# Transposed features stored feature by feature, and an interaction product that reads its operands in steps of 32

## The chip, the cores and the metric

The kernel runs on one core of a Trainium2 chip. The metric is the device time of one execution in microseconds. Two runs of the kernel before gave 450.46 and 451.39 us, median 450.92 us.

## The reference, cut to what matters

A batch of 2,048 samples has one dense feature vector and 26 embedding rows of 128 numbers each. All pairs of the 27 vectors are multiplied, and the products together with the dense vector go through three layers.

```
e = stack([tbl_0[ids[:, 0]], ..., tbl_25[ids[:, 25]]], axis=1)        # 2048 x 26 x 128
all_emb = concatenate([bottom[:, None, :], e], axis=1)                # 2048 x 27 x 128
gram = einsum('bfd,bgd->bfg', all_emb, all_emb)                       # the interaction product
z = gram[:, triu_i, triu_j]                                           # 351 pairs per sample
h = concatenate([z, bottom], axis=1)                                  # 479 columns
h = maximum(h @ W_top1 + b_top1, 0)                                   # 512
h = maximum(h @ W_top2 + b_top2, 0)                                   # 256
y = h @ W_top3                                                        # 1
```

Everything is float32.

## The kernel before, in words

The batch is cut into 4 superblocks (s) of 512 samples, a superblock into 4 tiles (r) of 128 samples, and two tiles make a half (h). The 26 tables are split: 20 or 21 per tile are gathered row by row from memory by GpSimd's indirect DMAs (L265, 82 per superblock, 328 in all), and 5 or 6 small "hot" tables are kept on the chip and picked by a product with a one-hot matrix (L503, L504). GpSimd's queue issues nothing but the gathers, in the order of the tiles; ahead of a tile's gathers it waits only for the tile's indices, which ScalarE copies to idx_cur (L411) once the tile's first interaction product of the superblock before has run.

For each tile TensorE (PE) turns the gathered rows, up to four features at a time, from samples by dimensions into dimensions by samples (`transpose_rows`, L517), and ScalarE (ACT) copies them from featP into **embT** (`copy_rows`, L437); the hot features come in that orientation from the one-hot product and are copied by `copy_hot` (L427), one feature of two tiles at a time. embT has 128 partitions (dimensions), two tiles, 128 samples and 32 places for features, of which 27 are used: the features of one sample lie side by side.

The interaction product (`gram_unit`, L531) takes four samples at a time: the stationary operand is the 122 columns of the four samples' features, the moving operand their 4 x 26 columns; of the 128 x 104 product only the four diagonal blocks are of use. Four such matmuls make a unit, eight units a tile. A float32 matmul appears in the trace as two records, each with its weight load. `copy_gram` (L271) copies the four diagonal blocks of a unit from gramP to gram, the first two on ScalarE, the other two on VectorE (DVE) or ScalarE. The tower follows: gram is transposed in pairs (L554), copied to zrow, transposed again (`pairsT`, L563, which reads zrow with steps of four elements), copied to zT, and three layers run over zT (L572, L576, L583, L589). `copy_post` makes these copies.

The order is written out by hand and is the same on PE, ACT and DVE: `half(s, h, more)` puts first the units of the half's first tile with the row transposes of its second tile between them, then the units of the second tile, then the steps of the tower, between which stand the hot picks and row transposes of the next half. featP, gramP and postP have two buffers each, which step by step are filled by PE and freed by the copying engine.

Of the kernel before, what the change touches and what calls it, by code (L numbers as in the profile page):

```python
# [5 lines left out]
P = 128  # L6
BATCH = 2048
TABLES = 26
NF = TABLES + 1
# [11 lines left out]
NHOT, NCOLD = len(HOT), len(COLD)  # L21
# [10 lines left out]
Q = 4  # L32
GPR = P // Q
GU = 4
UNITS = GPR // GU
NJ = NF - 1
# [5 lines left out]
REST = NSLOT - P  # L42
REST_AT = 64
MGROUPS = [list(range(m, min(m + 4, NJ // 2))) for m in range(0, NJ // 2, 4)]
GRAM_ROWS = (Q - 1) * 32 + NJ
W1_PARTS = 4

FGROUPS = [[list(range(f, min(f + 4, 1 + len(g)))) for f in range(0, 1 + len(g), 4)] for g in GATHERED]
# [15 lines left out]
def dlrm_tower(nc, bottom, ids, hot_ids, tables, w1, b1, w2, b2, w3, out):  # L64
# [7 lines left out]
    with ExitStack() as ctx:  # L72
        def sb(name, shape, dt=F32):
            return ctx.enter_context(nc.sbuf_tensor(name, shape, dt))

        def psum(name, shape):
            return ctx.enter_context(nc.psum_tensor(name, shape, F32))

        def sem(name):
            return ctx.enter_context(nc.semaphore(name))  # L80
# [6 lines left out]
        hot_idf = sb("hot_idf", [P, NSB, HALF], F32R)  # L87
        onehot = sb("onehot", [HP, 2, PARTS, max(CUT) // PARTS, HALF], F32R)
        rowid = {c: sb(f"rowid_{c}", [HP, c]) for c in sorted(set(CUT))}
        embT = sb("embT", [P, 2, P, 32])  # L90
        botT = sb("botT", [P, 2, HALF])
        gram = sb("gram", [P, NJ, 2 * GPR])
        zrow = sb("zrow", [P, 2 * P, Q])
        zT = sb("zT", [P, 3, HALF])
# [21 lines left out]
        featP = psum("featP", [P, 2, 4, P])  # L116
        gramP = psum("gramP", [P, 2, 512])
        idsP = psum("idsP", [P, 2, 2, HALF])
        postP = psum("postP", [P, 2, 512])
# [11 lines left out]
        consts_ready = sem("consts_ready")  # L131
# [9 lines left out]
        feat_free = [sem(f"feat_free_{b}") for b in range(2)]  # L141
# [58 lines left out]
        def used(ring, s, item):  # L200

            u = ring.index(item)
            return u % 2, s * len(ring[u % 2::2]) + u // 2
# [66 lines left out]
        def copy(eng, dst, src):  # L270
            return nc.vector.tensor_copy(dst, src) if eng is nc.vector else nc.scalar.copy(dst, src)  # L271

        def copy_gram(eng, b, r, u, part):

            lo = r % 2 * GPR + GU * u
            for q in (2 * part, 2 * part + 1):
                end = min(32 * q + 32, GRAM_ROWS)
                last = copy(eng, gram[32 * q:end, :, lo:lo + GU],
                            gramP[32 * q:end, b, 0:GU * Q * NJ].rearrange(
                                "p (g c) -> p c g", g=GU)[:, q * NJ:(q + 1) * NJ, :])  # L280
            return last

        def copy_post(eng, b, kind, h, c):

            if kind == "pairs":
                for x, m in enumerate(MGROUPS[c]):
                    at, n = SLOTS.index((m, 0)), 2 * m + 2
                    op = copy(eng, zrow[:, at:at + n, :].rearrange("p n q -> p (n q)"),
                              postP[:, b, x * P:x * P + Q * n])
            elif kind == "pairsT":  # L290
                src = postP[:, b, :].rearrange("p (q k g) -> p k g q", q=Q, k=2)
                if c == 0:
                    op = copy(eng, zT[:, 0:2, :].rearrange("p k (g q) -> p k g q", q=Q), src)
                else:
                    dst = zT[:, 2, :].rearrange("p (g q) -> p g q", q=Q)
                    for k in range(2):
                        op = copy(eng, dst[REST_AT * k:REST_AT * (k + 1), :, :], src[0:REST_AT, k, :, :])
            elif kind == "y":
                op = copy(eng, yrow[0:1, :], postP[0:1, b, 0:HALF])
            else:  # L300
                for k in range(2):
                    o = 2 * c + k
                    dst = (h1T if kind == "hidden1" else h2T)[:, o, :]
                    bias = (b1_sb if kind == "hidden1" else b2_sb)[:, o:o + 1]
                    src = postP[:, b, k * HALF:(k + 1) * HALF]
                    if eng is nc.vector:
                        op = nc.vector.tensor_scalar(dst, src, bias, 0.0, ALU.add, ALU.max)  # L307
                    else:
                        op = nc.scalar.activation(dst, src, ACT.Relu, bias=bias)  # L309
            return op  # L310
# [9 lines left out]

        @block.vector
        def _(dve):
            nc.vector.memset(embT[:, :, :, NF:32], 0.0).then_inc(consts_ready, 1)
            nc.vector.memset(zrow[:, NSLOT:, :], 0.0).then_inc(consts_ready, 1)
            nc.vector.memset(gram[(Q - 1) * 32:P, :, :], 0.0).then_inc(consts_ready, 1)
            nc.vector.memset(hot_idf[:].bitcast(F32), 0.0).then_inc(idf_zero, 1)
            dve.wait_ge(ident_ready, 1)
            nc.vector.tensor_copy(perm[:], ident[:].rearrange("p (q i) -> p i q", q=Q)).then_inc(consts_ready, 1)
# [77 lines left out]
        def _(act):  # L406
# [15 lines left out]
            def copy_hot(s, h, n):  # L422

                b, k = used(FEAT, s, ("hot", h, n))
                act.wait_ge(feat_full[b], k + 1)
                for tile in range(2):
                    last = nc.scalar.copy(embT[:, tile, :, 1 + NCOLD + n], featP[:, b, tile, :])  # L427
                last.then_inc(feat_free[b], 1)

            def copy_rows(s, r, g):  # L430

                b, k = used(FEAT, s, ("rows", r, g))
                act.wait_ge(feat_full[b], k + 1)
                feats = FGROUPS[r // 2][g]
                if g == 0:
                    nc.scalar.copy(botT[:, r // 2, r % 2 * P:(r % 2 + 1) * P], featP[:, b, 0, :])
                nc.scalar.copy(embT[:, r % 2, :, feats[0]:feats[-1] + 1],  # L437
                     featP[:, b, 0:len(feats), :].rearrange("p f b -> p b f")).then_inc(feat_free[b], 1)

            def run(steps, more=False):  # L440
                for s, step in steps:
# [32 lines left out]
        def _(pe):  # L474
            for r in range(ROWS):
                pe.sem_inc(rows_used[r], 1)
            pe.wait_ge(ident_ready, 1)
            pe.wait_ge(consts_ready, 6)

            def spread_ids(s, h, v):  # L480

# [38 lines left out]
            def gram_unit(s, r, u):  # L520
                b, k = used(GRAM, s, ("gram", r, u))
                if u == 0:

                    for side in range(2):
                        its = [x for x in FEAT[side::2] if x in HOT_OF[r // 2] or x[:2] == ("rows", r)]
                        fb, fk = used(FEAT, s, its[-1])
                        pe.wait_ge(feat_free[fb], fk + 2)
                pe.wait_ge(gram_free[b], 2 * k + 2)
                for m in range(GU):
                    at = (GU * u + m) * Q  # L530
                    last = nc.tensor.matmul(gramP[0:GRAM_ROWS, b, m * Q * NJ:(m + 1) * Q * NJ],  # L531
                                            embT[:, r % 2, at:at + Q, :].rearrange("p b f -> p (b f)")[:, 0:GRAM_ROWS],
                                            embT[:, r % 2, at:at + Q, 1:NF], start=True, stop=True)
                    if u == m == 0:
                        last.then_inc(rows_used[r], 1)
                last.then_inc(gram_full[b], 1)
# [120 lines left out]
```

## Time and profile before

| | |
|---|---|
| Median of the runs | 450.92 us (450.46 to 451.39) |
| The profiled execution, its span | 448.5 us |
| PE busy | 381.0 us, 2,748 records |
| GpSimd (POOL) busy | 313.7 us |
| VectorE busy | 191.2 us |
| ScalarE busy | 187.8 us |
| Interaction product L531 | 1,024 records, mean 284 ns |

The profiled execution has no time beside its span: from its first to its last instruction it is 448.5 us, and the device times of the runs include what lies around that. Matmul records overlap their successors, so a record's duration is more than its distance from the next; how fast PE goes is read from the distance. Busy shares are averages over the whole span, and the engines' work comes in stages.

### The profile page before, as it was taken

The page shows a single profiled execution, that of the slowest core. Times are in us where ns is not written, and L with a number is a line of the kernel's source. Part 1 is how long each engine was busy: PE and PEld are TensorE (multiplying, and loading weights), DVE is VectorE, ACT ScalarE, POOL GpSimd, SP SyncE. Part 2 cuts the span into 40 slices and gives each one's busy share as a digit, 9 for nine tenths or more (in the row PEclk, how much of TensorE's full clock was granted, in tenths as well). Part 3 has the DMA queues.
Part 4 walks back from the last instruction along what each step waited for, and adds up shares of the span by engine and source line. Part 5 has one row for each costly group of instructions (what it writes and reads, how often), then busy time and mean ns, then how long its engine had stood idle before and what let it go on. Part 6 is the DMA issues. An engine that isn't in the chain of part 4 may idle for free.

```text
span 448.5 us, 7790 instructions
## 1 busy us (share of the span) xinstructions
PE 381.0 (85%) x2748; PEld 354.8 (79%) x2748; DVE 191.2 (43%) x357; ACT 187.8 (42%) x663; POOL 313.7 (70%) x336
## 2 busy tenths in 40 slices
PE   1434999995999979995999979995999979996787
PEld 0434899984999879984999879985999879986775
DVE  6552657233571527224472437315373336410221
ACT  1223484345452554335542454426442354426331
POOL 4877777777777777777777777777777777777200
PEclk9976999997999989998899989999799989999799
DMA  5442622222222222222222212212222222222000
GB/s 108 155 158 86 186 73 54 53 60 53 61 54 53 60 58 52 53 52 58 57 54 51 58 52 57 53 51 58 59 53 53 53 53 55 54 53 54 23 1 0
DMA packets 17189, 27.93 MB, mean 62 GB/s; under 512 B 8082, under 2 KB 10650, under 8 KB 17172
## 3 DMA queue, kind: packets, MB, share of 16 engines
q0 software_dynamic: 10496, 21.52, 18.9%
q1 hardware_dynamic: 6676, 6.18, 4.5%
q8 instruction: 11, 0.18, 0.2%
q14 instruction: 6, 0.05, 0.0%
HBM read 27.67 MB, written 0.01 MB: 62 GB/s over the span
## 4 chain that ended last, share of the span: by engine, by line
POOL 68%; issue 23%; PE 5%; DMA 1%; ACT 1%; POOLq 0%; DVE 0%; DVEq 0%
POOL rows L265 68%; PE gramP L531 2%; PE postP L576 1%; DMA idx_all<-ids 1%; PE postP L583 1%; DMA rows<-table,idx_cur 1%; PE postP L572 0%; PE featP L517 0%; PE postP L554 0%; ACT zrow L271 0%; POOLq L72 0%; PE postP L589 0%; PE postP L563 0%; ACT zT L271 0%; ACT idx_cur L411 0%
## 5 line engine op out<-in xcount | busy, mean ns | idle before, releaser
L265 POOL DMA_INDIRECT rows<-table,idx_cur x328 | 312.8, 954 | 103.6 <-issue 99.6
L531 PE MATMUL gramP<-embT 128*122 128x104 f32 x1024 | 129.9, 284 | 0.7
L363 DVE TENSOR_TENSOR onehot<-idsP,rowid 125x1024 fp32r<-125x1024 f32 (+1 forms) x88 | 110.0, 1292 | 47.0 <-PE featP L504 25.7
L531 PEld LDWEIGHTS gramP<-embT 128*122 128x122 f32 x1024 | 125.0, 200 | 4.1 <-ACT gram L271 2.8
L503 PE MATMUL featP<-onehot,hot_hi 125*128 125x256 f32 x376 | 100.7, 304 | 10.1 <-DVE hot_lo L339 7.9
L271 ACT COPY gram<-gramP 32x104 f32<-32x104 f32 x320 | 75.3, 235 | 48.7 <-PE gramP L531 45.7
L504 PE MATMUL featP<-onehot,hot_lo 125*128 125x256 f32 x376 | 95.6, 290 | 0.0
L517 PE MATMUL featP<-ident,rows 128*128 128x128 f32 x344 | 57.4, 289 | 44.0 <-DMA rows<-table,idx_cur 29.8
L271 DVE COPY gram<-gramP 32x104 f32<-32x104 f32 x192 | 51.4, 268 | 94.5 <-PE gramP L531 93.2
L503 PEld LDWEIGHTS featP<-onehot,hot_hi 125*128 125x128 f32 x376 | 74.9, 199 | 11.6 <-issue 9.9
L437 ACT COPY embT<-featP 128x512 f32<-128x512 f32 x96 | 53.0, 557 | 66.6 <-PE featP L517 65.9
L517 PEld LDWEIGHTS featP<-ident,rows 128*128 128x128 f32 x344 | 42.3, 149 | 48.1 <-issue 36.2
L504 PEld LDWEIGHTS featP<-onehot,hot_lo 125*128 125x128 f32 x376 | 74.9, 199 | 0.3
L427 ACT COPY embT<-featP 128x128 f32<-128x128 f32 x88 | 26.6, 409 | 73.0 <-PE featP L504 73.0
L576 PE MATMUL postP<-zT,w_sb 128*128 128x256 f32 x192 | 46.6, 379 | 0.0
L576 PEld LDWEIGHTS postP<-zT,w_sb 128*128 128x128 f32 x192 | 36.4, 190 | 5.0
L307 DVE TENSOR_SCALAR h2T<-postP,b_sb 128x256 f32<-128x256 f32 x16 | 7.0, 479 | 68.2 <-PE postP L583 68.2
L583 PE MATMUL postP<-h1T,w_sb 128*128 128x256 f32 x128 | 29.2, 380 | 0.1
L583 PEld LDWEIGHTS postP<-h1T,w_sb 128*128 128x128 f32 x128 | 23.7, 190 | 3.4 <-ACT h1T L309 0.5
L307 DVE TENSOR_SCALAR h1T<-postP,b_sb 128x256 f32<-128x256 f32 x16 | 7.0, 479 | 33.8 <-PE postP L576 33.8
L572 PE MATMUL postP<-botT,w_sb 128*128 128x256 f32 x64 | 19.2, 381 | 0.2 <-ACT zT L271 0.2
L420 ACT CAST hot_hi<-rows 125x1024 fp32r<-125x1024 f32 (+1 forms) x6 | 6.7, 1116 | 26.9 <-DMA rows<-table 26.9
(32 smaller groups left out, 141.3 us busy)
## 6 DMA issues: line engine op xcount, KB each, us to landing
rows<-table,idx_cur POOLq DMA_INDIRECT x328, 2.5
rows<-table SPq DMA_DIRECT2D x4, 500.0 KB
rows<-table SPq DMA_DIRECT2D x2, 625.0 KB
rows<-bottom SPq DMA_DIRECT2D x16, 64.0 KB, 1.8
w_sb<-w SPq DMA_DIRECT2D x1, 1024.0 KB
w_sb<-w SPq DMA_DIRECT2D x1, 512.0 KB
idx_all<-ids SPq DMA_DIRECT2D x1, 168.0 KB, 3.7
y<-yrow SPq DMA_DIRECT2D x8, 1.0 KB
```

Of the source, the lines that this page charges most:

```text
L265: nc.gpsimd.indirect_dma_start(rows[:, r, k + 1, :], None, tables[t], bass.IndirectOffsetOnAxis(ap=idx_cur[:, r, k:k + 1], axis=0),).then_ ...
L271: return nc.vector.tensor_copy(dst, src) if eng is nc.vector else nc.scalar.copy(dst, src)
L363: nc.vector.tensor_tensor(onehot[:, at % 2, k, 0:m, :], idsP[0:HP, b, at % 2, :].unsqueeze(1).to_broadcast([HP, m, HALF]), rowid[CUT[n]][: ...
L427: last = nc.scalar.copy(embT[:, tile, :, 1 + NCOLD + n], featP[:, b, tile, :])
L437: nc.scalar.copy(embT[:, r % 2, :, feats[0]:feats[-1] + 1], featP[:, b, 0:len(feats), :].rearrange("p f b -> p b f")).then_inc(feat_free[b ...
L503: nc.tensor.matmul(acc, hot_hi[n][:, k * m + c, :], columns, start=first, stop=False)
L504: lo = nc.tensor.matmul(acc, hot_lo[n][:, k * m + c, :], columns, start=False, stop=end)
L517: last = nc.tensor.transpose(featP[:, b, m, :], rows[:, r, f, :], ident[:])
L531: last = nc.tensor.matmul(gramP[0:GRAM_ROWS, b, m * Q * NJ:(m + 1) * Q * NJ], embT[:, r % 2, at:at + Q, :].rearrange("p b f -> p (b f)")[: ...
L572: nc.tensor.matmul(bank, w1_sb[:, 3, col], botT[:, h, :], start=True, stop=False)
L576: last = nc.tensor.matmul(bank, w1_sb[:, part, col], zT[:, part, :], start=False, stop=part == 2)
L583: last = nc.tensor.matmul(postP[:, b, o * HALF:(o + 1) * HALF], w2_sb[:, k, o * P:(o + 1) * P], h1T[:, k, :], start=k == 0, stop=k == H1 / ...
```

## The change

embT becomes [128, tile, 4, 32, 32]: for a tile and a quarter of its samples (32 samples), the 32 places of features, and for each feature its 32 samples side by side. The copies into it (L427, L437) write 32 samples in a row. The interaction product takes its four samples one from each quarter; both operands now step by 32 elements from one feature to the next, and the stationary operand has all 128 columns, the unused places of features with it. The copies of the fourth block take 32 partitions in place of 26, so one memset of gram is left out. The samples of a unit come in another order, which the copies after `pairsT` put right; the first of them is made as two copies.

```diff
--- before.py
+++ after.py
@@ -42,7 +42,6 @@
 REST = NSLOT - P
 REST_AT = 64
 MGROUPS = [list(range(m, min(m + 4, NJ // 2))) for m in range(0, NJ // 2, 4)]
-GRAM_ROWS = (Q - 1) * 32 + NJ
 W1_PARTS = 4
 
 FGROUPS = [[list(range(f, min(f + 4, 1 + len(g)))) for f in range(0, 1 + len(g), 4)] for g in GATHERED]
@@ -87,7 +86,7 @@
         hot_idf = sb("hot_idf", [P, NSB, HALF], F32R)
         onehot = sb("onehot", [HP, 2, PARTS, max(CUT) // PARTS, HALF], F32R)
         rowid = {c: sb(f"rowid_{c}", [HP, c]) for c in sorted(set(CUT))}
-        embT = sb("embT", [P, 2, P, 32])
+        embT = sb("embT", [P, 2, Q, 32, GPR])
         botT = sb("botT", [P, 2, HALF])
         gram = sb("gram", [P, NJ, 2 * GPR])
         zrow = sb("zrow", [P, 2 * P, Q])
@@ -274,7 +273,7 @@
 
             lo = r % 2 * GPR + GU * u
             for q in (2 * part, 2 * part + 1):
-                end = min(32 * q + 32, GRAM_ROWS)
+                end = 32 * q + 32
                 last = copy(eng, gram[32 * q:end, :, lo:lo + GU],
                             gramP[32 * q:end, b, 0:GU * Q * NJ].rearrange(
                                 "p (g c) -> p c g", g=GU)[:, q * NJ:(q + 1) * NJ, :])
@@ -288,13 +287,13 @@
                     op = copy(eng, zrow[:, at:at + n, :].rearrange("p n q -> p (n q)"),
                               postP[:, b, x * P:x * P + Q * n])
             elif kind == "pairsT":
-                src = postP[:, b, :].rearrange("p (q k g) -> p k g q", q=Q, k=2)
-                if c == 0:
-                    op = copy(eng, zT[:, 0:2, :].rearrange("p k (g q) -> p k g q", q=Q), src)
-                else:
-                    dst = zT[:, 2, :].rearrange("p (g q) -> p g q", q=Q)
-                    for k in range(2):
-                        op = copy(eng, dst[REST_AT * k:REST_AT * (k + 1), :, :], src[0:REST_AT, k, :, :])
+                src = postP[:, b, :].rearrange("p (q k t g) -> p k t q g", q=Q, k=2, t=2)
+                for k in range(2):
+                    if c == 0:
+                        op = copy(eng, zT[:, k, :].rearrange("p (t q g) -> p t q g", t=2, q=Q), src[:, k, :, :, :])
+                    else:
+                        dst = zT[:, 2, :].rearrange("p (t q g) -> p t q g", t=2, q=Q)
+                        op = copy(eng, dst[REST_AT * k:REST_AT * (k + 1), :, :, :], src[0:REST_AT, k, :, :, :])
             elif kind == "y":
                 op = copy(eng, yrow[0:1, :], postP[0:1, b, 0:HALF])
             else:
@@ -320,9 +319,8 @@
 
         @block.vector
         def _(dve):
-            nc.vector.memset(embT[:, :, :, NF:32], 0.0).then_inc(consts_ready, 1)
+            nc.vector.memset(embT[:, :, :, NF:32, :].rearrange("p t q f g -> p (t q) f g"), 0.0).then_inc(consts_ready, 1)
             nc.vector.memset(zrow[:, NSLOT:, :], 0.0).then_inc(consts_ready, 1)
-            nc.vector.memset(gram[(Q - 1) * 32:P, :, :], 0.0).then_inc(consts_ready, 1)
             nc.vector.memset(hot_idf[:].bitcast(F32), 0.0).then_inc(idf_zero, 1)
             dve.wait_ge(ident_ready, 1)
             nc.vector.tensor_copy(perm[:], ident[:].rearrange("p (q i) -> p i q", q=Q)).then_inc(consts_ready, 1)
@@ -424,7 +422,8 @@
                 b, k = used(FEAT, s, ("hot", h, n))
                 act.wait_ge(feat_full[b], k + 1)
                 for tile in range(2):
-                    last = nc.scalar.copy(embT[:, tile, :, 1 + NCOLD + n], featP[:, b, tile, :])
+                    last = nc.scalar.copy(embT[:, tile, :, 1 + NCOLD + n, :],
+                                          featP[:, b, tile, :].rearrange("p (q g) -> p q g", q=Q))
                 last.then_inc(feat_free[b], 1)
 
             def copy_rows(s, r, g):
@@ -434,8 +433,9 @@
                 feats = FGROUPS[r // 2][g]
                 if g == 0:
                     nc.scalar.copy(botT[:, r // 2, r % 2 * P:(r % 2 + 1) * P], featP[:, b, 0, :])
-                nc.scalar.copy(embT[:, r % 2, :, feats[0]:feats[-1] + 1],
-                     featP[:, b, 0:len(feats), :].rearrange("p f b -> p b f")).then_inc(feat_free[b], 1)
+                nc.scalar.copy(embT[:, r % 2, :, feats[0]:feats[-1] + 1, :],
+                               featP[:, b, 0:len(feats), :].rearrange("p f (q g) -> p q f g", q=Q)
+                               ).then_inc(feat_free[b], 1)
 
             def run(steps, more=False):
                 for s, step in steps:
@@ -475,7 +475,7 @@
             for r in range(ROWS):
                 pe.sem_inc(rows_used[r], 1)
             pe.wait_ge(ident_ready, 1)
-            pe.wait_ge(consts_ready, 6)
+            pe.wait_ge(consts_ready, 5)
 
             def spread_ids(s, h, v):
 
@@ -527,10 +527,10 @@
                         pe.wait_ge(feat_free[fb], fk + 2)
                 pe.wait_ge(gram_free[b], 2 * k + 2)
                 for m in range(GU):
-                    at = (GU * u + m) * Q
-                    last = nc.tensor.matmul(gramP[0:GRAM_ROWS, b, m * Q * NJ:(m + 1) * Q * NJ],
-                                            embT[:, r % 2, at:at + Q, :].rearrange("p b f -> p (b f)")[:, 0:GRAM_ROWS],
-                                            embT[:, r % 2, at:at + Q, 1:NF], start=True, stop=True)
+                    at = GU * u + m
+                    last = nc.tensor.matmul(gramP[:, b, m * Q * NJ:(m + 1) * Q * NJ],
+                                            embT[:, r % 2, :, :, at].rearrange("p q f -> p (q f)"),
+                                            embT[:, r % 2, :, 1:NF, at], start=True, stop=True)
                     if u == m == 0:
                         last.then_inc(rows_used[r], 1)
                 last.then_inc(gram_full[b], 1)
```

## Rows read from the trace of the kernel before

**Rows 1.** Page of the profile, its head: span, busy time and share of each engine.

```profile
span 448.5 us, 7790 instructions
...
PE 381.0 (85%) x2748; PEld 354.8 (79%) x2748; DVE 191.2 (43%) x357; ACT 187.8 (42%) x663; POOL 313.7 (70%) x336
```

**Rows 2.** The chain that ended last, shares of the span by engine.

```profile
POOL 68%; issue 23%; PE 5%; DMA 1%; ACT 1%; POOLq 0%; DVE 0%; DVEq 0%
```

**Rows 3.** Costliest groups; busy, mean ns of one, idle before and its releaser.

```profile
L265 POOL DMA_INDIRECT rows<-table,idx_cur x328 | 312.8, 954 | 103.6 <-issue 99.6
```

**Rows 4.** Stretches between gather deadlines: length, busy time of each engine, PEclk, DMA.

```profile
110.30:161.00 50.70, 48.12 (x354) 45.14 (x354) 23.36 (x44) 22.79 (x83) 38.43 (x41) 0.96 0.22 57
161.00:212.50 51.50, 45.38 (x333) 42.50 (x333) 21.47 (x42) 22.30 (x81) 38.78 (x42) 0.94 0.21 55
...
sum 357.20, PE 324.72 PEld 304.36 DVE 150.89 ACT 158.62 POOL 269.94; mean PE 46.39 PEld 43.48 DVE 21.56 ACT 22.66 POOL 38.56
```

**Rows 5.** Time line of PE, 300 to 350 us: start, length, record, idle before.

```profile
304.96 0.60 PE L517 MATMUL featP<-ident,rows 128*128 128x128 f32 x4
...
314.98 1.11 PE L517 MATMUL featP<-ident,rows 128*128 128x128 f32 x4 [3.56 <-DMA rows<-table,idx_cur]
...
334.91 0.65 PE L563 MATMUL postP<-ident,zrow 128*128 128x128 f32 x4
```

**Rows 6.** Time line of all engines from 417 us to the end.

```profile
417.24 1.11 PE L517 MATMUL featP<-ident,rows 128*128 128x128 f32 x4 [3.55 <-DMA rows<-table,idx_cur]
...
418.14 1.82 PE L531 MATMUL gramP<-embT 128*122 128x104 f32 x8
...
420.00 0.48 ACT L271 COPY gram<-gramP 32x104 f32<-32x104 f32 x2 [1.03 <-PE gramP L531]
420.00 0.55 DVE L271 COPY gram<-gramP 32x104 f32<-32x104 f32 x2 [5.73 <-PE gramP L531]
420.19 8.42 PE L531 MATMUL gramP<-embT 128*122 128x104 f32 x72
...
432.80 1.22 ACT L271 COPY zT<-postP 128x512 f32<-128x512 f32 x3 [0.90 <-PE postP L563]
...
433.43 0.70 PE L572 MATMUL postP<-botT,w_sb 128*128 128x256 f32 x2 [0.20 <-ACT zT L271]
...
433.97 1.46 PE L576 MATMUL postP<-zT,w_sb 128*128 128x256 f32 x6
```

**Rows 7.** Stretches of the end: length, busy time, records, granted clock.

```profile
418.20:419.90 1.70, 1.70 (x10) 1.70 (x10) 0.00 (x0) 0.58 (x1) 0.00 (x0) 0.50 0.14 39
421.00:428.00 7.00, 7.00 (x65) 7.00 (x65) 4.00 (x15) 3.52 (x15) 0.00 (x0) 0.99 0.00 0
```

**Rows 8.** Instructions of line L563: duration in ns, min/median/max.

```profile
L563 PEld LDWEIGHTS postP<-ident,zrow x64: 195/209/217, 78.5 to 432.8; 128*128 128x128 f32 x64
L563 PE MATMUL postP<-ident,zrow x64: 280/283/357, 78.6 to 433.0; 128*128 128x128 f32 x64
```

**Rows 9.** Instructions of line L517: duration in ns, min/median/max.

```profile
L517 PEld LDWEIGHTS featP<-ident,rows x344: 137/141/265, 39.2 to 419.8; 128*128 128x128 f32 x172
L517 PE MATMUL featP<-ident,rows x344: 270/273/473, 39.2 to 420.0; 128*128 128x128 f32 x172
```

**Rows 10.** Groups of copies by line and shape: busy, mean ns of one.

```profile
L437 ACT COPY embT<-featP 128x512 f32<-128x512 f32 x80 | 47.4, 592 | 66.4 <-PE featP L517 65.9
...
L427 ACT COPY embT<-featP 128x128 f32<-128x128 f32 x88 | 26.6, 409 | 73.0 <-PE featP L504 73.0
...
L271 ACT COPY zT<-postP 128x512 f32<-128x512 f32 x8 | 4.7, 586 | 0.9 <-PE postP L563 0.9
L436 ACT COPY botT<-featP 128x128 f32<-128x128 f32 x16 | 4.6, 286 | 1.0 <-PE featP L517 0.8
...
L437 ACT COPY embT<-featP 128x256 f32<-128x256 f32 x8 | 3.1, 383 | 0.1
...
L328 DVE COPY perm<-ident 128x128 f32<-128x128 f32 x1 | 0.2, 163 | 0.0
```

## The prediction

> **What bounds the kernel now.** I read the page's head and its shares first, then the chain of waits, then the stretches between gathers, and last the time line of the end. The head [rows 1] makes PE look like the limit: 85% busy against POOL's 70%. The chain [rows 2] says otherwise: 68% of the span hangs on POOL and 23% on "issue", PE has 5%. The group behind it [rows 3] is one line: 328 indirect gathers, 312.8 us busy plus 103.6 us idle before them, nearly all "issue". That is 416.4 us of a 448.5 us span, one gather each 1.27 us, and nothing between them waits for another engine after the start. So up to about 417 us POOL's queue is the clock of the kernel, and everything else only has to keep up.
>
> PE keeps up narrowly. Between gather deadlines [rows 4] it is busy 48.12 of 50.70 us in one kind of half and 45.38 of 51.50 us in the other, so 2.6 and 6.1 us are free, and 32.5 us over the seven halves. The time line shows the free time as waits of the row transposes for gathers, 3.56 us ahead of one tile's last large group [rows 5], 3.55 us ahead of the very last one [rows 6]. The end [rows 6] is PE's own: after the last gather it transposes, does 8 and then 72 records of the interaction product, then the tower; 31 us in all, in which PE and the copies alternate.
>
> **The change, part by part.**
>
> *The interaction product (L531), the part that can cost.* 512 matmuls make 1,024 records, 128 in each half of a superblock, 80 after the last gather. Now they read runs of 26 or 122 neighbours; changed, each element, of the stationary and of the moving side, lies 32 elements (128 bytes) from the one before, and the stationary has 128 columns instead of 122. In the steady end stretch 65 records take 7.00 us, 108 ns each [rows 7]. No L531 record of before shows the new reading, so I bound it.
> - Below: 108 ns. A gain is excluded, since as many columns stream and 6 more are loaded; those 6 are worth 108 x 6/122 = 5 ns at most.
> - Nearest row: the transposes of zrow (L563) load a stationary of 128 float32 elements 16 bytes apart. Their loads have a median of 209 ns [rows 8], against 141 ns for the row transposes (L517), whose stationary is contiguous [rows 9]. Spacing is what counts, as load and stream overlap: four L563 records take 0.65 us, four L517 records 0.60 us [rows 5]. Less the last record's own length (283 and 273 ns, the medians of rows 8 and 9) and divided by 3 that is 122 and 109 ns. So a load of 128 scattered elements fits into 122 ns.
> - Above: ScalarE's copy of a hot feature writes 128 elements 128 bytes apart in 409 ns, the same size written side by side takes 286 ns [rows 10]: 0.96 ns more per element, 123 ns per 128. Added to a load, 108 + 123 + 5 = 236 ns.
> - Between: VectorE's copy to perm reads 128 elements 128 bytes apart in 163 ns, overhead included [rows 10]. So a read at this very step costs 1.27 ns per element at most there.
>
> I take 122 ns: same engine, same operand side, same type, and a read, where ScalarE's row is a write. The moving side at the same 122/128 = 0.95 ns per element needs 104 x 0.95 = 99 ns and hides under the load, if each element is read once per record.
>
> The Trainium skill speaks against the change here: "Advanced Engine Details and Errata", section Memory Cachelines, says that an SBUF line holds 16 bytes and that an access pattern which goes to another line with each access is penalised. Rows 8 and 9 agree (209 against 141 ns). [...]
>
> *What 14 ns does.* Per half 128 x 14 ns = 1.8 us more on PE, less than the 2.6 us free in the tighter half: before 417 us it costs nothing, the cover being the waits for the gathers. That cover is gone at (2.6 + 6.1) us / 256 = 34 ns per record, a spacing of 142 ns. From there all further time is paid. In the end nothing covers: 72 x 14 ns = 1.0 us. The 8 records before them ran at the half clock after a 3.55 us idle (1.82 us, granted clock 0.50 [rows 6, 7]); I add 0.1 us, between nothing and the same 13% of 1.82. The gram copies behind each unit (0.48 us on ACT, 0.55 us on DVE for two [rows 6]) stay under a unit's 8 x 122 = 0.98 us; the last quarter's 32 partitions for 26 change no row length.
>
> *The hot and row copies on ScalarE (L427, L437).* The 88 hot copies write side by side now: 409 towards 286 ns, 88 x 123 = 10.8 us off ACT [rows 10]. ACT is not on the path: no hot copy stands after the last gather, and before it a PE that is early only waits for gathers longer. Worth 0. The large row copies wrote runs of four; 592 ns against 586 ns for the zT copy that writes its 512 in order [rows 10]: 0, and in the end 72 records wait behind a unit of the earlier tile anyway.
>
> *The zT copies (L271).* One copy of 128x512 becomes two of 128x256, four per half in place of three. 586 ns becomes 2 x 383 ns, by the 128x256 copy [rows 10]: +0.18 us. It is on the end's path: the first product of the tower (L572) starts as the copies go [rows 6] and needs the buffer that they free. Where halves overlap, start steps lie beside it. +0.2 us.
>
> *Start.* One memset of gram less on VectorE, the embT memset the same size: both long before PE's first transposes, and PE waits for gathers later; 0. No DMA or queue is moved, no wait is added; one count of a start semaphore goes from 6 to 5.
>
> **Sum.** 1.0 + 0.1 + 0.2 = +1.3 us on the profiled span of 448.5, that is 449.8; the median of the runs lies 2.4 us above that span, so 450.9 + 1.3 = **452.2 us**. At 108 ns it would be 451.1, at 142 ns 450.9 + 72 x 0.034 + 0.5 = 453.9.
>
> **The rivals.** Above 142 ns PE takes POOL's place. The price is then 1.024 us per ns and record, less the 32.5 us that are free, less the slow starts that vanish with the idle: the last one shows four transposes in 1.11 instead of 0.60 us and eight records in 1.82 instead of 8 x 0.108 us and a tail, say 1.0 [rows 5 to 7], 1.3 us, four times (one per superblock, [rows 5] has the third), 5.2 us.
> 1. *The moving side reads every element twice.* A float32 record spends two clocks on each column: six records of 256 columns in the tower take 1.46 us [rows 6], at most 243 ns each, where 256 clocks at 2.4 GHz are 107 ns and 512 clocks 213 ns. If the pattern is walked twice and a column is not held, L531 needs 208 reads x 0.95 = 198 ns, 90 more than now: 450.9 + 92 - 32.5 - 5.2 = 505 us, slower. It sits in L531's stream and decides from 142 ns. For it: nothing before shows a scattered moving operand. Against: a column held for its two clocks needs one read, which is what I take as the likelier of the two.
> 2. *The scatter adds to the load instead of hiding in it.* 209 - 141 = 68 ns on top of a contiguous load, 108 + 68 + 5 = 181 ns: 450.9 + 75 - 32.5 - 5.2 = 488 us. For it: the load durations differ by that. Against: the spacing differs only by 13 ns.
> 3. *PE reads at 128 bytes as badly as ScalarE writes.* 236 ns: 450.9 + 131 - 32.5 - 5.2 = 544 us. For it: the step is 128 bytes as here, not 16. Against: the perm row, a read, is under it.
> 4. *The lighter ScalarE makes it faster.* At most what PE waits for it; with 10.8 us less the gathers' 416 us still stand. Over 2%, 9 us, would need a third of the end.
>
> **How the numbers follow.** Forecast (spacing 108 to 142 ns) 0.62, rival 1 0.17, rival 2 0.11, rival 3 and dearer 0.08, rival 4 0.02. The forecast's own range is 450.2 to 454. The whole range goes up to the two nearer rivals: 450.2 to 506, which leaves out rival 3, rival 4 and the edges. Faster by over 2% 0.02, within 2% 0.62, slower 0.36; 2% (9 us) is about what a measurement of this kernel can tell from no change.
>
> **What would show it.** Right: L531's loads near 209 ns and a unit of eight near 0.98 us in the end stretch; waits of L517 for gathers shorter by about 1.8 us a half but still there; the chain still two thirds POOL; L427 near 290 ns and no shift from it; 72 records in about 9.4 us. Wrong: loads or streams of L531 above 142 ns, no waits of PE for gathers, a chain made of L531, and POOL waiting for idx_cur or done long before the end.

## The result and the profile after

The changed kernel takes **557.75 us** (556.56 and 558.95) against 450.92 us: a ratio of 1.236 with a 95% interval of 1.228 to 1.244. The forecast was 452.2 us, the range went to 506 us. The change made the kernel slower by nearly a quarter.

The page of the changed kernel: its span, the busy time of the engines, PE's busy share and its granted clock in tenths over 40 slices, and the chain of waits by engine and by line.

```profile
span 554.7 us, 7797 instructions
...
PE 517.8 (93%) x2748; PEld 496.2 (89%) x2748; DVE 190.1 (34%) x356; ACT 187.4 (34%) x671; POOL 313.1 (56%) x336
...
PE   0519999999999999999999999999999999999987
...
PEclk9859867999599976999589985999779995999769
...
PE 90%; DMA 5%; SPq 2%; ACT 1%; issue 1%; DVE 1%; DVEq 0%
PE gramP L531 46%; PE featP L503 9%; PE featP L504 8%; PE postP L576 7%; PE featP L517 6%; PE postP L583 5%; DMA rows<-table 5%; PE postP L572 3%; PE postP L554 2%; PE postP L589 1%; PE postP L563 1%; SPq L217 1%; PE idsP L486 1%; DVE h2T L306 1%; ACT embT L425 1%
```

The chain has changed hands. Before, it was POOL's [rows 2]; now PE has 90% of it, and the interaction product alone 46%. PE's busy time grew from 381.0 us [rows 1] to 517.8 us, by 136.8 us, and its idle time shrank from 448.5 - 381.0 = 67.5 us to 554.7 - 517.8 = 36.9 us, by 30.6 us. The difference, 106.2 us, is what the span grew by. The clock row has fives and sevens inside the steady part, where PE is busy without a break.

The interaction product of the kernel before, and then the groups of the changed kernel, by line and shape (busy time, mean ns of one, idle time before and what ended it):

```profile
L531 PE MATMUL gramP<-embT 128*122 128x104 f32 x1024 | 129.9, 284 | 0.7
```

```profile
L264 POOL DMA_INDIRECT rows<-table,idx_cur x328 | 312.3, 952 | 114.9 <-issue 99.0 <-ACT idx_cur L409 15.8
L531 PE MATMUL gramP<-embT 128*128 128x104 f32 x1024 | 265.6, 434 | 0.0
L531 PEld LDWEIGHTS gramP<-embT 128*128 128x128 f32 x1024 | 258.1, 345 | 0.5 <-issue 0.4
...
L436 ACT COPY embT<-featP 128x512 f32<-128x512 f32 x80 | 47.5, 594 | 38.3 <-PE featP L517 37.4
...
L425 ACT COPY embT<-featP 128x128 f32<-128x128 f32 x88 | 19.0, 269 | 78.8 <-PE featP L504 78.8
...
L270 ACT COPY zT<-postP 128x256 f32<-128x256 f32 x16 | 5.2, 375 | 1.3 <-PE postP L563 0.9
```

POOL's gathers cost what they did [rows 3] and now wait longer for indices: 15.8 us for idx_cur, where before they waited 4.0 us, once. ScalarE copies idx_cur only after PE has used the tile before. L531 has 265.6 us in place of 129.9. The hot copies (L425, once L427) became cheaper, 269 ns for 409 [rows 10]; the large row copies did not, 594 for 592.

The end of the time line, which answers to [rows 6], and two stretches of it, which answer to [rows 7]:

```profile
506.08 2.18 PE L531 MATMUL gramP<-embT 128*128 128x104 f32 x8
...
515.71 18.11 PE L531 MATMUL gramP<-embT 128*128 128x104 f32 x72
...
539.02 1.28 ACT L270 COPY zT<-postP 128x256 f32<-128x256 f32 x4 [0.90 <-PE postP L563]
```

```profile
516.00:520.00 4.00, 4.00 (x18) 4.00 (x17) 0.84 (x4) 1.08 (x5) 0.00 (x0) 1.00 0.00 0
524.00:528.00 4.00, 4.00 (x18) 4.00 (x18) 1.10 (x5) 0.97 (x5) 0.00 (x0) 0.50 0.00 0
```

The 72 records of the interaction product took 8.42 us before and take 18.11 us now, 252 ns each. The two stretches show how much of this is PE's clock: none. With a granted clock of 1.00 there are 18 records in 4.00 us, and with a clock of 0.50 there are 18 as well. So PE's clock does not set the distance of these records (runs 1 to 3 below show that the reading of the operands does). It matters to what comes after them.

### The profile page after: what moved, and what is told of

Same layout as the page of the kernel before. It is cut to its first block, busy times and chain, and to the rows that moved or that the text cites. A ratio compares the mean times of both kernels' runs of the same rounds, so it can differ in the third digit from the quotient of the medians.

```text
span 554.7 us, 7797 instructions
## 1 busy us (share of the span) xinstructions
PE 517.8 (93%) x2748; PEld 496.2 (89%) x2748; DVE 190.1 (34%) x356; ACT 187.4 (34%) x671; POOL 313.1 (56%) x336
## 4 chain that ended last, share of the span: by engine, by line
PE 90%; DMA 5%; SPq 2%; ACT 1%; issue 1%; DVE 1%; DVEq 0%
PE gramP L531 46%; PE featP L503 9%; PE featP L504 8%; PE postP L576 7%; PE featP L517 6%; PE postP L583 5%; DMA rows<-table 5%; PE postP L572 3%; PE postP L554 2%; PE postP L589 1%; PE postP L563 1%; SPq L217 1%; PE idsP L486 1%; DVE h2T L306 1%; ACT embT L425 1%
## 5 line engine op out<-in xcount | busy, mean ns | idle before, releaser
L531 PE MATMUL gramP<-embT 128*128 128x104 f32 x1024 | 265.6, 434 | 0.0
L531 PEld LDWEIGHTS gramP<-embT 128*128 128x128 f32 x1024 | 258.1, 345 | 0.5 <-issue 0.4
L503 PE MATMUL featP<-onehot,hot_hi 125*128 125x256 f32 x376 | 107.0, 317 | 11.7 <-DVE hot_lo L337 9.4
L504 PE MATMUL featP<-onehot,hot_lo 125*128 125x256 f32 x376 | 100.9, 301 | 0.0
L503 PEld LDWEIGHTS featP<-onehot,hot_hi 125*128 125x128 f32 x376 | 80.0, 213 | 13.0 <-issue 11.8
L504 PEld LDWEIGHTS featP<-onehot,hot_lo 125*128 125x128 f32 x376 | 79.7, 212 | 0.3
L517 PE MATMUL featP<-ident,rows 128*128 128x128 f32 x344 | 54.5, 278 | 13.7 <-ACT embT L425 13.5
L517 PEld LDWEIGHTS featP<-ident,rows 128*128 128x128 f32 x344 | 47.6, 157 | 16.1 <-issue 13.8
L425 ACT COPY embT<-featP 128x128 f32<-128x128 f32 x88 | 19.0, 269 | 78.8 <-PE featP L504 78.8
L554 PE MATMUL postP<-perm,gram 128*128 128x128 f32 x104 | 16.4, 292 | 0.7 <-issue 0.7
```

Source lines behind the costliest of these rows:

```text
L503: nc.tensor.matmul(acc, hot_hi[n][:, k * m + c, :], columns, start=first, stop=False)
L504: lo = nc.tensor.matmul(acc, hot_lo[n][:, k * m + c, :], columns, start=False, stop=end)
L517: last = nc.tensor.transpose(featP[:, b, m, :], rows[:, r, f, :], ident[:])
L531: last = nc.tensor.matmul(gramP[:, b, m * Q * NJ:(m + 1) * Q * NJ], embT[:, r % 2, :, :, at].rearrange("p q f -> p (q f)"), embT[:, r % 2, ...
L554: last = nc.tensor.transpose(postP[:, b, x * P:(x + 1) * P], gram[:, 2 * m:2 * m + 2, :].rearrange("p j g -> p (j g)"), perm[:].rearrange( ...
```

## The experiments

All distances below are medians of the distances between the starts of successive records of a line, read from the trace. A reader finds them from a row as (length - a record's own length) / (count - 1). The diffs are shortened. The names in them: `steps_w`, `steps_x` are the two operands of the changed kernel; `row_w`, `row_x` are 128 and 104 elements side by side in the same tile of embT. Runs 1 and 10 were executed ten times each, the others once; the thirteen executions of the kernel before beside run 10 lie between 449.08 and 452.37 us.

**1. The layout without the steps.**

```diff
-  matmul(acc, steps_w, steps_x)
+  matmul(acc, row_w, row_x)
```

> The changed kernel with its new layout and all its new copies, but the interaction product reads 128 and 104 neighbouring elements of the same tile for its two operands (so its products are not those of the reference; nothing else differs). All theories put the loss into the reading of the product's operands, so all expect L531's records about 112 ns apart (108 ns plus six more columns to load) and about 451 us, 450 to 454. If the time stays over 460 us, the layout's copies or something else of the change has a share and all of them are wrong.

Measured: 451.65 us against 451.62 us, ratio 0.9996 (0.9984 to 1.0007), records 112 ns apart. From its page, busy times, chain and interaction product:

```profile
PE 384.4 (85%) x2748; PEld 358.9 (80%) x2748; DVE 190.0 (42%) x356; ACT 184.0 (41%) x671; POOL 314.4 (70%) x336
...
POOL 68%; issue 23%; PE 6%; DMA 1%; ACT 1%; POOLq 0%; DVE 0%; DVEq 0%
...
L537 PE MATMUL gramP<-embT 128*128 128x104 f32 x1024 | 134.9, 291 | 0.1
```

The chain is POOL's again. So the new layout, its copies on ScalarE, the fourth zT copy and the missing memset cost nothing together. The whole loss is in the two operands of L531.

**2 and 3. One operand at a time.**

```diff
-  matmul(acc, steps_w, steps_x)
+  matmul(acc, steps_w, row_x)      # 2
+  matmul(acc, row_w, steps_x)      # 3
```

> Only the stationary operand steps by 32 elements; the moving one is 104 neighbours (products not those of the reference). Theory L, the scattered load is the slow one, about 2 ns for each of its 128 elements: records 252 ns apart as in the changed kernel, about 558 us. Theory M, the moving operand is the slow one since it is read twice per record, 208 reads at 1.2 ns: the load of 128 scattered elements fits into 122 ns as the zrow row has it, 452 us. Theory C, neither alone is slow and the two scattered streams get in each other's way: 122 to 130 ns, 452 us.

> Only the moving operand steps by 32 elements; the stationary one is 128 neighbours (products not those of the reference). Theory L: the moving side hides under the load, 112 ns, 451 us. Theory M: 252 ns, 558 us. Theory C: 112 to 130 ns, 452 us, and only both together give 252.

Measured: 515.97 us with the stationary operand scattered, 476.08 us with the moving one. The 72 records of the end, first of run 2, then of run 3:

```profile
477.34 15.88 PE L537 MATMUL gramP<-embT 128*128 128x104 f32 x72
```

```profile
441.23 13.11 PE L537 MATMUL gramP<-embT 128*128 128x104 f32 x72
```

The distances are 219 and 180 ns, and no theory had them. Both operands are slow by themselves, and one price for an element fits both: 128 x 1.67 = 214 and 104 x 1.67 = 174 ns, with 5 and 6 ns on top. Side by side, the 128 loaded elements fit into 112 ns, and 104 streamed ones into no more. By this fit a scattered element takes 1.67 ns. Theory M is out: it put the whole loss on the moving operand, and run 2 is slow without a scattered one. Whether a moving element is read once at this price or twice at half of it is not shown. Theory L was right that the load is slow, but the moving side is slow as well; theory C was right only in that the two also hinder each other. Together they give 252 ns, more than either, less than the sum of the increases.

**4. Little of it: the free time of PE.**

```diff
+  if u < 1: matmul(acc, steps_w, steps_x)
+  else:     matmul(acc, row_w, row_x)
```

> Both operands step by 32 in the first of a tile's eight units only, the other seven read neighbours (products of those not those of the reference). Mean spacing about (252 + 7 x 112) / 8 = 130 ns, 22 ns over that of before and under the 34 ns from which PE takes POOL's place by the prediction. If that threshold stands: no cost before the last gather, one unit of 8 x 0.14 = 1.1 us in the end and a little for the other units, 452 to 454 us. If PE's free time before the gathers is not really free (rival to the threshold): 1,024 x 22 ns = 22 us more, 473 us.

Measured: 453.7 us. A scattered unit and the seven others at the end:

```profile
423.59 2.10 PE L538 MATMUL gramP<-embT 128*128 128x104 f32 x8
425.51 6.42 PE L540 MATMUL gramP<-embT 128*128 128x104 f32 x56
```

The scattered records (L538) are 252 ns apart, the others (L540) 112 ns, so the mean is 130 ns, 22 ns above that of before. Paid in full, that would be 22 us; the run is 2.1 us longer. Its last gather ends at 419.7 us, in run 1 at 418.7, and the rest is in the end. Of the some 9 us that PE was said to have free per superblock this run uses 256 x 22 ns = 5.6 us; so much is free. Where the free time ends was not tried.

**5, 6 and 7. Which steps hurt.** Each of a tile's eight units got a step of its own.

```diff
+  spaced(k, n) = flat[:, 0:n * k] with a step of k
+  matmul(acc, spaced(k, 128), row_x)        # 5
+  matmul(acc, row_w, spaced(k, 104))        # 6
+  transpose(tacc, spaced(k, 128), ident)    # 7
```

> The eight units of a tile read the stationary operand in steps of 1, 2, 4, 8, 16, 32, 28 and 12 elements, the moving one side by side (products not those of the reference). Steps of 32 alone gave 219 ns. Theory line: a read that uses one element of a 16-byte line costs twice, however far the next line is, so 112 ns at steps 1 and 2, 219 ns at 4, 8, 12, 16, 28 and 32. Theory bank: it is the distance of 128 bytes that hurts, as lines that far apart share a bank; then 4 stays near the 122 ns of the zrow row, 28 and 12 (7 and 3 lines) stay near it too, and the cost grows through 8 and 16 to 219 at 32.

> The same for the moving operand: steps of 1, 2, 4, 8, 16, 32, 28 and 12 in the eight units, the stationary one side by side (products not those of the reference). Steps of 32 alone gave 180 ns. Theory line: 112 ns at 1 and 2, 180 ns at all others. Theory bank: 112 to 120 ns at 4, 12 and 28, 180 ns at 32, 8 and 16 between.

> The product is replaced by four transposes per unit, as those of rows and zrow, with the stationary operand in steps of 1, 2, 4, 8, 16, 32, 28 and 12 (products not those of the reference; half as many records, 512). It asks why the zrow row misled. Theory kind: a transposing load starts from a faster rate than the load of a product, so that twice its cost still fits into about 120 ns: 109 ns at 1 and 2, 120 ns at 4 and at all further steps, 32 included. Theory step: the kind does not matter and zrow was cheap since its step is 16 bytes: 120 ns at 4, about 219 ns at 32.

Run 5, the eight units of one tile in order (steps 1, 2, 4, 8, 16, 32, 28, 12):

```profile
338.15 1.04 PE L540 MATMUL gramP<-embT 128*128 128x104 f32 x8
339.02 1.10 PE L542 MATMUL gramP<-embT 128*128 128x104 f32 x8
...
340.40 2.01 PE L544 MATMUL gramP<-embT 128*128 128x104 f32 x8
...
342.68 2.05 PE L546 MATMUL gramP<-embT 128*128 128x104 f32 x8
...
345.00 1.88 PE L548 MATMUL gramP<-embT 128*128 128x104 f32 x8
...
347.16 1.90 PE L550 MATMUL gramP<-embT 128*128 128x104 f32 x8
...
349.33 1.96 PE L552 MATMUL gramP<-embT 128*128 128x104 f32 x8
...
351.34 2.28 PE L554 MATMUL gramP<-embT 128*128 128x104 f32 x8
```

Run 6, the units with steps 1, 2, 4 and 32:

```profile
366.36 1.03 PE L540 MATMUL gramP<-embT 128*128 128x104 f32 x8
367.23 1.06 PE L542 MATMUL gramP<-embT 128*128 128x104 f32 x8
...
368.56 1.66 PE L544 MATMUL gramP<-embT 128*128 128x104 f32 x8
...
374.31 1.61 PE L550 MATMUL gramP<-embT 128*128 128x104 f32 x8
```

Run 7, units with steps 1, 2, 32, 4 and 12:

```profile
354.61 0.60 PE L541 MATMUL gramP<-ident,embT 128*128 128x128 f32 x4
355.04 0.64 PE L543 MATMUL gramP<-ident,embT 128*128 128x128 f32 x4
...
361.25 0.61 PE L551 MATMUL gramP<-ident,embT 128*128 128x128 f32 x4
...
370.45 0.76 PE L545 MATMUL gramP<-ident,embT 128*128 128x128 f32 x4
...
374.01 0.77 PE L555 MATMUL gramP<-ident,embT 128*128 128x128 f32 x4
```

| step (elements) | 1 | 2 | 4 | 8 | 16 | 32 | 28 | 12 |
|---|---|---|---|---|---|---|---|---|
| stationary, ns | 112 | 118 | 233 | 239 | 218 | 220 | 227 | 267 |
| moving, ns | 112 | 112 | 188 | 189 | 178 | 180 | 193 | 185 |
| stationary of a transpose, ns (commonest distance at full clock) | 109 | 120 | 120 | 111 | 113 | 111 | 118 | 127 |

The two upper rows jump between 2 and 4 elements, from 8 to 16 bytes, and do not grow from there to 128 bytes: theory line holds and theory bank falls. The Trainium skill, "Advanced Engine Details and Errata", section Memory Cachelines, asks for at least two hits on a 16-byte line; these runs agree, and give the size: for the load it is about a doubling. Not all of it is the line: a step of 12 has 267 ns where 16 has 218, and no run here says why.

The runs took 505.1, 462.6 and 448.3 us, the last with half the records. Run 7 answers what led the prediction astray. Once a unit is under way, the load of a transpose takes any of these steps within 127 ns, the step of 32 included. Only the first distance of a unit that had to wait is longer, up to 230 ns at full clock; the rows at 370.45 and 374.01 have such a one. The unit with a step of 32 at 361.25 did not wait and has 109, 111 and 111 ns. The zrow transposes were not cheap because their step is short. They were cheap because they are transposes.

**8. Half of it.**

```diff
+  if u < 4: matmul(acc, steps_w, steps_x)
+  else:     matmul(acc, row_w, row_x)
```

> Both operands step by 32 in the first four units of each tile, the other four read neighbours (products of those not those of the reference). Mean spacing (252 + 112) / 2 = 182 ns, as much as with the moving steps alone (180 ns, 476.1 us). If the mean spacing and PE's free time set the time alone: 476 to 479 us. If the stretches of 252 ns also lower the granted clock, and this is paid by the work behind them as in the changed kernel (mean clock 0.865, against 0.98 with one operand stepping): up to 486 us and a mean clock under 0.95.

Measured: 497.43 us, mean clock 0.923. That is 21 us more than run 3 with nearly the same mean distance, and more than either expectation. Its two lines (L538 scattered, L540 side by side), and below them the L540 records of run 4:

```profile
L538 PE MATMUL gramP<-embT 128*128 128x104 f32 x512 | 134.6, 435 | 0.2
...
L540 PE MATMUL gramP<-embT 128*128 128x104 f32 x512 | 80.1, 322 | 0.0
```

```profile
L540 PE MATMUL gramP<-embT 128*128 128x104 f32 x896 | 117.6, 286 | 0.1
```

The 512 records that read side by side took 80.1 us here. At run 4's rate they would take 117.6 x 512 / 896 = 67.2 us. So in busy time, in which records overlap, 13 us of the 21 are paid by records that read nothing scattered. By distance it is more: 174 of them start at a granted clock of 0.50 and lie 213 ns apart in place of 112, which makes 17.6 us.

**9. Per element or per record, and what the two streams do to each other.**

```diff
+  u = 2, 3: stream 52, 26 scattered columns     u = 6: load 64 scattered, stream 104 side by side
+  u = 4, 5: load 64, 32 scattered columns       u = 7: load 128 side by side, stream 52 scattered
```

> Steps of 32 as in the changed kernel, with fewer columns in some of a tile's units (products of those not those of the reference): units 0 and 1 as changed; 2 and 3 stream 52 and 26 scattered columns; 4 and 5 load 64 and 32 scattered columns; 6 loads 64 scattered and streams 104 neighbours; 7 loads 128 neighbours and streams 52 scattered. Theory max: each scattered element costs 1.67 ns on its own stream, plus about 6 ns, and the longer of load and stream sets the distance: 252, 252, 219, 219, 180, 180, 113, 112 ns. Theory share: the two streams hinder each other as well, a fifth to a third of the shorter one: about 252, 252, 235, 228, 200, 190, 113, 112 ns. Theory fixed: the cost is one of the instruction and not of its elements: near 252 in units 2 to 5, 219 in unit 6, 180 in unit 7.

Units 1, 2, 3, 4, 5 and 7 of one tile in order:

```profile
349.96 2.17 PE L540 MATMUL gramP<-embT 128*128 128x104 f32 x8
...
352.40 2.00 PE L542 MATMUL gramP<-embT 128*128 128x52 f32 x8
...
354.68 1.87 PE L544 MATMUL gramP<-embT 128*128 128x26 f32 x8
...
357.40 1.77 PE L546 MATMUL gramP<-embT 128*64 128x104 f32 x8
...
359.88 1.67 PE L548 MATMUL gramP<-embT 128*32 128x104 f32 x8
...
363.42 1.02 PE L552 MATMUL gramP<-embT 128*128 128x52 f32 x8
```

Measured: 515.49 us. The distances are 252, 251, 235, 225, 198, 187, 112 and 112 ns for the eight units. Theory share had 252, 252, 235, 228, 200, 190, 113 and 112. So the cost is one of the elements: the longer stream sets the distance, and about a fifth of the shorter stream's time is added when both are scattered: 219 + 0.19 x 174 = 252. The Trainium skill, "TensorE: Matmul & The Clock Gate", section Step-by-step: what each phase is for, says that TensorE reads its two operands through independent ports and that a load takes no read bandwidth from the running matmul. That is not what these runs show for scattered operands. The fifth itself is a fit; where the two streams meet is not shown.

**10. Two samples side by side.** The whole computation, with embT as [128, tile, 64, 32, 2].

```diff
-  embT = sb("embT", [P, 2, Q, 32, GPR])
+  embT = sb("embT", [P, 2, Q * GPR // 2, 32, 2])
-  matmul(..., embT[:, r % 2, :, :, at] as (q f), embT[:, r % 2, :, 1:NF, at])
+  matmul(..., embT[:, r % 2, four:four + Q, :, at % 2] as (q f), embT[:, r % 2, four:four + Q, 1:NF, at % 2])
```

> The whole computation, with two samples side by side for each feature in place of 32: the product reads both operands in steps of 2 elements, so two of each 16-byte line's four elements stand in each pass over it, and the copies write runs of 2 or 8. If it is the use of one element per line that costs (the sweeps had 118 ns for a stationary and 112 ns for a moving operand at step 2): records 118 ns apart, 451 to 453 us, no difference from before that can be told. If any scatter costs once both operands have it: records over 142 ns and more than 455 us.

Measured: 451.66 us against 451.59 us, ratio 1.002 (0.9999 to 1.0044). Its product and its hot copies:

```profile
L532 PE MATMUL gramP<-embT 128*128 128x104 f32 x1024 | 140.3, 293 | 0.0
...
L425 ACT COPY embT<-featP 128x128 f32<-128x128 f32 x88 | 19.2, 275 | 72.3 <-PE featP L504 72.3
```

The records are 118 ns apart, as the sweep had it at a step of 2. Most of what the change gave ScalarE is kept (275 ns for a hot copy, against 409 before and 269 in the changed kernel), and the product costs next to nothing more. It is no gain over before, since ScalarE was never on the path.

**11. The same records in another order.**

```diff
+  if m % 2 == 0: matmul(acc, steps_w, steps_x)
+  else:          matmul(acc, row_w, row_x)
```

> Both operands step by 32 in every other matmul of a unit, the others read neighbours (products of those not those of the reference): as many of each kind as in the run with steps in four of eight units, in another order. At a change of kind the scattered load of 219 ns meets a short stream, and the scattered stream of 180 ns a short load, so the distances should be about 223, 252, 190 and 112 ns, a mean of 194. The runs whose granted clock stayed near 0.98 (one operand stepping, and the sweep of the moving one) all ended 11 us under 450.9 + 1.024 (mean spacing - 108) - 37.7. Theory clock: it is the long stretches of 252 ns that lower the clock; broken up they don't, mean clock 0.96 or more and 450.9 + 88 - 37.7 - 11 = 490 us. Rival: the clock falls with the number of records that step in both operands, whatever their order; mean clock about 0.92 and, with the 19 us by which the run with four of eight units lies above that line, 509 us.

Measured: 481.36 us, mean clock 0.982. The clock row of its page:

```profile
PEclk9967999999999999999999999999999999999999
```

Run 8 has as many scattered matmuls, and it takes 16 us more at a clock of 0.923. Here the scattered ones stand singly and the clock stays up once the start is over. Theory clock holds in that. The distances came in another order than expected: 294 ns inside a scattered matmul, 236 ns after it, 109 ns around the others, a mean of 187 where 194 were expected, and the time lies below the expected 490 us.

Put into the prediction's own formula, 450.9 + 1.024 x (mean distance - 108) - 37.7, the runs in which PE sets the time come out so:

| run | mean distance, ns | formula, us | measured, us | difference | mean clock |
|---|---|---|---|---|---|
| 2, stationary steps | 219 | 526.9 | 516.0 | -10.9 | 0.980 |
| 3, moving steps | 180 | 486.9 | 476.1 | -10.8 | 0.978 |
| 6, sweep of the moving one | 167 | 473.7 | 462.6 | -11.1 | 0.981 |
| 11, every other | 187 | 494.1 | 481.4 | -12.7 | 0.982 |
| 5, sweep of the stationary one | 204 | 511.8 | 505.1 | -6.7 | 0.966 |
| changed kernel | 252 | 560.7 | 557.75 | -2.9 | 0.865 |
| 8, four of eight | 182 | 489.0 | 497.4 | +8.4 | 0.923 |
| 9, columns | 196 | 503.8 | 515.5 | +11.7 | 0.870 |

Where the clock stays near 0.98, all four lie 11 to 13 us under the formula. The changed kernel lies 8 us above that line, and the hot picks show where. Their lines before and in the changed kernel:

```profile
L503 PE MATMUL featP<-onehot,hot_hi 125*128 125x256 f32 x376 | 100.7, 304 | 10.1 <-DVE hot_lo L339 7.9 <-issue 1.5 <-ACT embT L427 0.7
L504 PE MATMUL featP<-onehot,hot_lo 125*128 125x256 f32 x376 | 95.6, 290 | 0.0
```

```profile
L503 PE MATMUL featP<-onehot,hot_hi 125*128 125x256 f32 x376 | 107.0, 317 | 11.7 <-DVE hot_lo L337 9.4 <-issue 2.0
L504 PE MATMUL featP<-onehot,hot_lo 125*128 125x256 f32 x376 | 100.9, 301 | 0.0
```

They are busy 11.6 us more for the same work. In busy time records overlap; added up from start to start, without PE's idle time, the hot picks and the row transposes (L517) take 3.7, 3.1 and 1.2 us more than in run 2, together 8.0. So of the loss of 106.8 us some 8 us go to the lower clock behind the scattered stretches, the rest to the scattered reading itself.

Most of the constant 11 us, by which the formula takes too little off, lies in the slow starts that vanish. The formula has four of them, 5.2 us. The trace of before has seven stretches at a granted clock of 0.50 between 107 and 421 us, in which PE is busy 25.25 us; run 2 has a clock of 1.00 from 43.4 to 493.9 us. Records of the product lie 206 ns apart in these stretches and 107 outside, so about half of the 25.25 us goes with them. By this estimate they are worth some 12 us, 7 more than the formula has. The other 4 us were not traced.

## Why the prediction was wrong

- **What bounds the kernel** was read rightly. With the operands side by side the change costs nothing (run 1), and a mean of 22 ns more per record costs 2.1 us (run 4). The idle time that the change used up, 30.6 us, is close to the 32.5 us read from [rows 4].
- **The price of the scattered reading is the step that failed.** It was sized at 122 - 108 = 14 ns per record and measures 252 - 108 = 144 ns. The prediction took it from the load of the zrow transposes as the nearest row: same engine, same operand side, same type. It differed in one thing that was not weighed: it was the load of a transpose. In run 7 transposes under way lie no more than 127 ns apart at any step. The rise from 141 ns [rows 9] to 209 ns [rows 8] was the hint; it became rival 2, with a chance of 0.11, because the spacing hid it. For an ordinary load the raise is 219 - 112 = 107 ns.
- **The moving side** was put at 99 ns, hidden under the load, from the same row. Alone it takes 180 ns. That step failed too, and for the same reason.
- **The upper end of the bounds**, 236 ns from ScalarE's scattered writes, was nearer than the row chosen, and it was still too low: it priced one scattered stream, and two hinder each other.
- **The rivals.** Rival 3 (544 us) had the right side, nearly the right size and the place; its price came from the scattered write, 0.96 ns more per element, where PE's load pays 107 / 128 = 0.84 ns, and it had no second stream; the two errors partly cancel. Rival 2 had the right place at half the size. Rival 1 put the whole cost on the moving side, at 198 ns, and the load at nothing; run 2 has 219 ns with the load alone scattered. The range stopped at 506 us because rival 3 had been given 0.08.
- **The step from a price to a time** came out near the result partly by luck. With 144 ns the formula gives 560.7 us, against 557.75. But it takes some 11 us too little off, mostly because the slow starts were put at 5.2 us where the trace of before holds some 12 by the estimate above, and it lacks the 8 us of the lower clock behind the scattered stretches. The two nearly cancel.
- **The copies.** L427 went from 409 to 269 ns and L437 stayed, both without any effect, as forecast. The zT copies cost less than forecast: four take 1.28 us in the end where three took 1.22, 0.06 us and not 0.18.
- **The lower granted clock** in the steady part was not foreseen at all. The prediction had expected the slow starts to vanish, and in runs 2, 3 and 11 they did.

## What to carry to other kernels

Before a layout is chosen for the engine that writes it, look at the step with which TensorE will read it: in these runs one float32 operand at a step of 1 or 2 elements cost 112 to 118 ns per record, and at steps of 4 to 32 elements 178 to 267 ns. A layout in between, two samples side by side, kept nearly all the gain in the copies, with no loss that could be told. And a row of another kind of instruction is a weak price for a new access pattern: compare how much it rose over its own unscattered twin, and ask whether its distance had slack to hide that rise.

## What the runs showed of the hardware that was not expected

- One float32 element at a step of 32 cost TensorE about 1.67 ns on either operand, by a fit to 219 ns for 128 and 180 ns for 104 elements. With both operands scattered, the distance was the same at a granted clock of 1.00 and of 0.50 (18 records in 4.00 us in both).
- The two operands' streams were not independent once both were scattered: 252 ns against 219 and 180 alone, and 225 ns still with only 26 scattered columns in the stream.
- PE was granted the lower clock in stretches in which it was 100% busy: 0.50 from 524 to 528 us of the changed kernel, inside the run of 72 records 252 ns apart. At 219 or at 180 ns the clock stayed up for nearly the whole run (0.980 and 0.978). Why 252 ns does it and 219 ns does not stays open; that the order of the scattered records counts, the unbroken stretch, and not only their number, is what runs 8 and 11 show. Neither 252 ns nor two scattered operands are needed for it. In run 9 (0.870) most records of units 2 to 5, 235 to 187 ns apart, start at a clock of 0.50, and in run 5 (0.966), with the stationary operand alone scattered, the clock falls six times between 79 and 486 us.
